# Linear attention in layer 0: key-value products head by head instead of in pairs of heads

### Which function is being tuned?

```python
q = (src @ Wq + bq).reshape(b, s, H, DH)        # H = 16, DH = 64, s = 512
k = (src @ Wk + bk).reshape(b, s, H, DH)
v = (src @ Wv + bv).reshape(b, s, H, DH)
Q = jax.nn.elu(q) + 1.0
K = jax.nn.elu(k) + 1.0
KV = jnp.einsum('bshd,bshm->bhdm', K, v)
Z = 1.0 / (jnp.einsum('bshd,bhd->bsh', Q, K.sum(axis=1)) + EPS)
o = jnp.einsum('bshd,bhdm,bsh->bshm', Q, KV, Z).reshape(b, s, H * DH)
attn_out = o @ Wo + bo
```

### What does the change do?

Each pair's product is split into its two heads. For head h of a pair the stationary matrix is the head's 64 key columns, written to partitions and array columns 64h to 64h+63; the moving matrix is that head's 64 value columns and a column of ones. V is laid out with a column of ones behind every head in place of every pair. The number of K^T V matmuls goes from 32 to 64 a row; the two heads of a pair and token tile follow each other. ScalarE's copies keep their number and shape and read other columns of PSUM.

```diff
-    VW = P + 1
+    VW = DH + 1
...
-        V = s.sb("V", [P, TPB, PAIRS, VW])
+        V = s.sb("V", [P, TPB, 2 * PAIRS, VW])
...
                         for t in range(TPB):
-                            last = pe.matmul(nd[g % 2][:, 0, k * VW:(k + 1) * VW], K[:, t, p * P:(p + 1) * P], V[:, t, p, :],
-                                             start=(t == 0), stop=(t == TPB - 1))
+                            for h in range(2):
+                                last = pe.matmul(nd[g % 2][h * DH:(h + 1) * DH, 0, k * VW:(k + 1) * VW], K[:, t, p * P + h * DH:p * P + (h + 1) * DH],
+                                                 V[:, t, 2 * p + h, :], start=(t == 0), stop=(t == TPB - 1))
...
-                        act.activation(KV[part, 2 * g:2 * g + 2, part], src[:, :, part], ACT.Copy)
-                        last = act.activation(KV[part, 2 * g:2 * g + 2, P + k:P + k + 1], src[:, :, P:VW], ACT.Copy)
+                        act.activation(KV[part, 2 * g:2 * g + 2, part], src[:, :, 0:DH], ACT.Copy)
+                        last = act.activation(KV[part, 2 * g:2 * g + 2, P + k:P + k + 1], src[:, :, DH:VW], ACT.Copy)
...
-                    dve.tensor_tensor(V[:, t, c * 4:(c + 1) * 4, 0:P], proj[u % 2][:, :].rearrange("p (a n) -> p a n", n=P),
-                                      bv[:, c * 512:(c + 1) * 512].rearrange("p (a n) -> p a n", n=P), ALU.add).then_inc(kv_out, 1)
+                    dve.tensor_tensor(V[:, t, c * 8:(c + 1) * 8, 0:DH], proj[u % 2][:, :].rearrange("p (a n) -> p a n", n=DH),
+                                      bv[:, c * 512:(c + 1) * 512].rearrange("p (a n) -> p a n", n=DH), ALU.add).then_inc(kv_out, 1)
...
-            dve.memset(V[:, :, :, P:VW], 1.0).then_inc(preset, 1)
+            dve.memset(V[:, :, :, DH:VW], 1.0).then_inc(preset, 1)
```

### What did one profiled run look like?

One profiled execution on the slowest core, in us unless ns is written; L12 is line 12 of the kernel. 1 busy time (PEld: TensorE's weight loads), 2 busy tenths in 40 slices (PEclk: granted clock), 3 DMA queues, 4 the chain that ended last, 5 costly groups with the idle time before them and its releaser, 6 DMA issues. The chain is left out here.

```text
span 3649.2 us, 56982 instructions
## 1 busy us (share of the span) xinstructions
PE 2464.7 (68%) x19990; PEld 1766.3 (48%) x19990; DVE 2058.7 (56%) x4745; ACT 1356.0 (37%) x2364; POOL 794.2 (22%) x753
## 2 busy tenths in 40 slices
PE   6998941734150588804279999998615296978994
PEld 4655631523050588702245555556613275966773
DVE  5555567255829133354778888883345695452125
ACT  4444410332200023012158888883214332433432
POOL 0000001200057121073042000001354871114200
PEclk9999975766555799557579999999857698987997
DMA  5000000210020246210000000004510003731000
GB/s 174 1 1 0 0 2 15 66 28 3 0 61 31 47 139 204 83 41 5 20 32 17 1 2 1 1 1 136 158 41 26 20 0 106 223 109 41 29 0 28
DMA packets 156420, 172.92 MB, mean 47 GB/s; under 512 B 55333, under 2 KB 125739, under 8 KB 155595
## 3 DMA queue, kind: packets, MB, share of 16 engines
q1 hardware_dynamic: 135322, 127.39, 12.3%
q0 software_dynamic: 20912, 43.22, 3.9%
HBM read 124.61 MB, written 45.94 MB: 47 GB/s over the span
## 5 line engine op out<-in xcount | busy, mean ns | idle before, releaser
L2461 DVE CUSTOM_DVE_ANT_0 decayed_sd<-decayed_sc,decayed_decay 128x512 f32<-128x512 f32 x512 | 331.7, 686 | 85.6 <-PE decayed_sc L2338 85.4
L2416 ACT ACTIVATE decayed_pr<-decayed_sd,decayed_shift 128x512 f32<-128x512 f32 x512 | 339.0, 713 | 49.3 <-DVE decayed_shift L2468 49.0
L2350 PEld LDWEIGHTS decayed_tr<-all_ident,decayed_pr 128*128 128x128 f32 x2048 | 223.6, 140 | 175.2 <-ACT decayed_pr L2416 101.1
L2350 PE MATMUL decayed_tr<-all_ident,decayed_pr 128*128 128x128 f32 x2048 | 276.8, 278 | 11.1 <-ACT decayed_pt L2423 10.8
L460 PE MATMUL experts_up<-experts_xt,experts_w 128*128 128x256 f32 x1140 | 271.1, 384 | 0.0
L460 PEld LDWEIGHTS experts_up<-experts_xt,experts_w 128*128 128x128 f32 x1140 | 210.8, 194 | 24.4
L386 POOL DMA_INDIRECT rows_in<-L_T,all_slot x128 | 149.1, 1165 | 138.1 <-SPq L2265 82.2
L2475 DVE COPY decayed_pt<-decayed_tr 128x512 f32<-128x512 f32 x256 | 173.3, 685 | 2.6 <-PE decayed_tr L2350 2.6
L437 POOL DMA_DIRECT2D rows_out<-experts_y x121 | 87.4, 723 | 363.6 <-DVE experts_y L522 199.8
L694 PEld LDWEIGHTS moe_down<-moe_w,moe_h 128*128 128x128 f32 x1024 | 132.0, 192 | 56.6 <-issue 55.7
L2423 ACT ACTIVATE decayed_pt<-decayed_tr 128x512 f32<-128x512 f32 x256 | 138.2, 591 | 37.0 <-PE decayed_tr L2350 37.0
(11 more groups left out here) (508 smaller groups left out, 5493.6 us busy)
## 6 DMA issues: line engine op xcount, KB each, us to landing
experts_w<-in_L_experts SPq DMA_DIRECT2D x78, 384.0 KB, 3.4
experts_w<-in_L_experts SPq DMA_DIRECT2D x43, 579.0 KB, 4.0
experts_tok<-rows_in SPq DMA_DIRECT2D x121, 128.0 KB, 3.5
rows_out<-experts_y POOLq DMA_DIRECT2D x121, 128.0 KB, 3.5
fir_band<-bands SPq DMA_DIRECT2D x16, 768.0 KB, 7.6
rows_in<-linear_zero SPq DMA_DIRECT2D x43, 128.0 KB, 1.9
experts_w<-in_L_experts SPq DMA_DIRECT2D x8, 514.0 KB, 3.3
experts_b<-in_L_experts_b SPq DMA_DIRECT2D x43, 64.0 KB, 4.3
```

The costliest lines, as they stand in the source:

```text
L2350: last = pe.transpose(tr[u % TURNED][:, t * P:(t + 1) * P], pr[:, u % RING, t * P:(t + 1) * P], m.ident[:, :])
L2416: act.activation(pr[:, u % RING, :], sd[:, u % RING, :], ACT.Exp, bias=shift[:, u % RING:u % RING + 1]).then_inc(exp_ready, 1)
L2461: dve.tensor_tensor_reduce(out=sd[:, u % RING, :], in0=sc[h][:, :], in1=decay[:, qt, :], scale=1.0, scalar=-3.0e38, op0=ALU.mult, op1=ALU. ...
```

### How fast was the old version?

| | us |
|---|---|
| median of 3 runs | 3658.37 (3649.19 to 3660.01) |
| profiled execution, its own time | 3650.99 |
| span of the profile | 3649.2 |
| TensorE matmul busy | 2464.7 (68%), 19990 records |
| VectorE busy | 2058.7 (56%) |
| ScalarE busy | 1356.0 (37%) |
| K^T V matmuls (line 1334), all rows | 58.5, 512 records |
| ScalarE copies into KV (lines 1399 and 1400) | 64 each, median 272 and 156 ns |

### What was predicted before the run?

The prediction took TensorE's K^T V, a serial piece of all 8 rows, to set the stage's time. Q times KV starting about 3.2 us earlier a row gave 26 us over eight rows, hence 3632 us, range 3620 to 3655 us.

### What happened to the run time?

New time over old: 0.9933, so faster.

The changed kernel takes 3634.14 us (median of 6 runs, 3629.3 to 3639.92) against 3660.81 us for the kernel before (6 runs, 3649.19 to 3664.03): the ratio is 0.9933, with a 95% interval of 0.9916 to 0.9949, and the medians lie 26.7 us apart. The profiled execution took 3634.38 us, with a span of 3632.6 us.

What follows compares the result with a forecast made beforehand.

Steps and rivals of the forecast that it cites:

- TensorE sets the time of this stage: K^T V to Q times KV: TensorE needs 7.31 us for 64 records; the stage is serial, 8.07 us in each of 8 rows.
- A record on half the columns with half the stream takes half the time, 57 ns: K^T V records: halved in both directions, each takes 57 ns instead of 114 ns, from 113 against 227 ns elsewhere.
- The halves overlap: K^T V on TensorE: both halves run side by side, 64 x 57 ns = 3.65 us a row.
- Group time 0.91 us: K^T V on TensorE: one of a row's groups takes 0.91 us, from 3.65 us a row.
- ScalarE's copies then hold back the third group: K^T V: group 2 starts only when group 0 is copied, at about 143.3 us; one group's copies take 0.68 us.
- Switching halves could cost some 20 ns a record: K^T V: halves take turns, 1024 records pay 20 ns each, 20 us added, 3678 us; slower by over 0.3% had chance 0.04.
- The sum of 26 us: K^T V to Q times KV: Q times KV starts about 3.2 us earlier a row, 26 us over eight rows.
- The phases behind are only moved forward: Phases after this stage: they start earlier but are otherwise unchanged; no size of their own given.

### Why was the prediction right?

The main cause of the measured outcome is that the two 64-column halves of the array work at the same time. With the same small products all on one half the kernel took 3659.76 us, ratio 1.0001 to the kernel before, against 3634.14 us with both halves, and K^T V took 7.68 us a row instead of 4.07. Both operands had to be halved as well: with two halves and 129 value columns a row took 7.26 us, with 128 key columns and 65 value columns 7.25 us, and the time was near 3661 us both times (one run each).

Point by point:

- *TensorE sets the time of this stage, and the stage lies in full on the path of each of 8 rows.* Right. The stretch from the start of K^T V to Q times KV fell from 8.07 to 4.84 us in the row that was forecast, and by 25.6 us over all 8 rows; the phase ended 25.9 us earlier, of which 0.8 us was there before the first K^T V began.
- *A record on half the columns with half the stream takes half the time, 57 ns, from 113 ns against 227 ns in another phase.* Right: 58 ns in one unbroken run on one half. The two rows behind it had 24 and 32 moving columns, so they priced the load of the stationary columns; that the stream halves too was taken along without a row, and it mattered, as 129 columns on each half cost 110 ns for two records and won nothing. Both kinds of record in the other phase ran at a granted clock of 0.50 (1.2 GHz) and K^T V at 1.00 (2.4 GHz); that did no harm, since only their ratio was used. The stretch of the other phase (start and end us, length, TensorE busy and records, granted clock, DMA share, GB/s):

```profile
1450.00:1459.00 9.00, 9.00 (x59) 0.50 1.02 295
```

- *The halves overlap, as matmuls on quarters of the array do in layer 2.* Right, and it was the step that decided: without it the sum is nought, as the run on one half shows. The Trainium skill, "TensorE: Matmul & The Clock Gate", section "Part 3: Packing small matmuls — row/col tiling", says that matmuls at different tile positions run concurrently in the same array; the trace agrees, with two starts every 58 ns.
- *Group time 0.91 us, and ScalarE's copies then hold back the third group, by 0.4 us.* Both sizes missed, in opposite directions. The first group took 0.98 us, and the third was held back by 0.07 to 0.14 us only (a pause of 116 to 195 ns before its first record, where it is about 51 ns before the second group). The two misses cancel: the end of the fourth group was forecast 4.04 us after the start and came at 4.07, and Q times KV was forecast at 4.84 and came at 4.84. That this agrees to the last digit is luck; in other rows it came at up to 4.92.
- *Switching halves could cost some 20 ns a record and make it slower, 3678 us.* It did not happen: a record on the other half starts 7 ns behind its partner, and a pair starts every 58 ns, as often as one record alone. The 134 ns a record in layer 2, from which the 20 ns came, were no switching cost either: four records on the four quarters start 6 to 7 ns apart, and the next four 454 ns after the first, for streams of 512 columns.
- *The sum of 26 us and a time of 3632 us.* The medians differ by 26.7 us (19 to 31 by the interval), and the time is 3634.14 us, as the kernel before was 2.4 us slower in these runs than in the three on which the forecast stood.
- *The phases behind are only moved forward.* Not fully so in the profiled pair. Layer 3's causal attention took 126.3 us instead of 118.0, and this hid a third of the gain in the two spans. Of four other kernels two took 118 us there and two 126 us, and the gain did not decide which, so nothing ties it to the change; why it differs is open.

### What carries over to other kernels?

A product that leaves quarters of the array unused is worth splitting only if all three hold: fewer stationary columns, fewer moving columns, and both halves at work at once. Leaving out any one of the three lost the whole gain here. Let consecutive matmuls go to different halves: with four in a row on each half more than a third of the gain was lost (3644.07 us instead of 3634.14). And look in the same trace for places where parts of the array are already in use: one told in advance that they work side by side, another what a record on half the columns costs, while the busy shares told nothing.

### What did the runs show of the hardware?

- TensorE started matmuls out of program order, for the sake of the other half. In the run with four matmuls in a row on each half, a record of the other half started 6 ns behind the fifth of eight, ahead of three earlier ones, and the record that is written as the 32nd of a row was the 35th to start. What was said of the kernel before, that TensorE works through its program in order, is therefore not strict for matmuls on different halves. Strict order would let the halves meet only at the ends of the runs: 7 x 58 + 6 = 412 ns for 8 records, 52 ns each, where 38 ns were measured. The Trainium skill, "TensorE: Matmul & The Clock Gate", section "Part 3: Packing small matmuls — row/col tiling", says that matmuls keep program order in start and end and that only weight loads are pulled ahead; in these float32 matmuls, of two records each, the measured starts differ from that, and the measurement decides. How far ahead the engine looks was not measured beyond this one arrangement.
- A whole-array record with 65 moving columns is no faster than one with 129: 112 ns each at a granted clock of 1.00, and the load of its 128 stationary columns is what is left to pace it: with 64 stationary and 65 moving columns, all on one half, a record started every 58 ns.
- One phase far behind the change has two lengths about 8 us apart. They go with the number of GpSimd copies that take about 1540 ns instead of 410: 10 of 32 in three kernels, 18 or 19 in three others. These 8 us are half of the 16.6 us between the two profiled spans, so these spans alone would have misjudged the change.
